# Both LayerNorms' 1/sqrt(var + eps) as exp(-ln(var + eps)/2) on ScalarE

## The diff under test

The first LayerNorm computes ln(var + eps) from PSUM on ScalarE and then exp(-0.5 of it), into a buffer that now has two halves; VectorE only multiplies. The second does the same for the 128x1 variance of a tile. The instruction that selects one table set stands at the start of ScalarE's program. VectorE's two reciprocals go, and in the routing loop its aggregation of the moments no longer stands behind one.

```diff
@@ -161,8 +161,7 @@
         x_sb = w[:, bias_words:bias_words + K_CHUNKS * GP * GROUPS_OF_IMAGES].rearrange("p (g c n) -> p g c n", c=K_CHUNKS, n=GP)
         squares = at([P, GT])
         spread = at([P, 2, GT])
-        inv = at([P, GT])
-        inv = at([P, GT])
+        inv = at([P, 2, GT])
         cb_f = at([HEADS, 2, GT])
         cb_r = at([HEADS, GT])
         cb_m = at([HEADS, GT])
...
@@ -573,11 +572,12 @@
         @block.scalar
         def _(act):
             s = nc.scalar
+            s.preload_act_table_set("natural_log_exp_and_others")
             act.wait_ge(S["embed_loaded"], 16)
             act.wait_ge(S["consts_made"], 1)
 
 
-            ahead_by_lag(act, {"spread_done": 1, "q_done": 2, "k_done": 2})
+            ahead_by_lag(act, {"inv_done": 1, "q_done": 2, "k_done": 2})
 
             def embed(i, r, known, n):
                 if live(known, 0, n):
...
@@ -588,7 +588,9 @@
                                  bias=wp[:, C_TOKB:C_TOKB + 1]).then_inc(S["h_placed"], 1)
                 if live(known, 1, n):
                     act.wait_ge(S["var_mm"], i + 1)
-                    s.activation(spread[:, 1 - r], bank[3][:, 0:GT], ACT.Sqrt, bias=eps[:, :]).then_inc(S["spread_done"], 1)
+                    s.activation(spread[:, 1 - r], bank[3][:, 0:GT], ACT.Ln, bias=eps[:, :]).then_inc(S["logged"], 1)
+                    act.wait_ge(S["logged"], i)
+                    s.activation(inv[:, 1 - r], spread[:, 1 - r], ACT.Exp, scale=-0.5).then_inc(S["inv_done"], 1)
                 if live(known, 2, n):
                     act.wait_ge(S["qk_mm"], i + 1)
                     s.activation(qT[:, ds((i - 2) * GT, GT)], bank[4][:, 0:GT], ACT.Copy, scale=SCALE
...
@@ -638,8 +640,10 @@
                         s.activation(h_tok[:, i], bank[i % 2][:, 0:P], ACT.Copy).then_inc(S["h_rowed"], 1)
                     if i0 <= i - 1 < i1:
                         act.wait_ge(S["moments_done"], i)
-                        s.activation(sd2[:, (i - 1) % 2:(i - 1) % 2 + 1], moments[:, (i - 1) % 2, 1:2], ACT.Sqrt,
-                                     bias=eps[:, :]).then_inc(S["sd_done"], 1)
+                        q = slice((i - 1) % 2, (i - 1) % 2 + 1)
+                        s.activation(sd2[:, q], moments[:, (i - 1) % 2, 1:2], ACT.Ln, bias=eps[:, :]).then_inc(S["logged"], 1)
+                        act.wait_ge(S["logged"], GROUPS_OF_IMAGES + i)
+                        s.activation(rstd2[:, q], sd2[:, q], ACT.Exp, scale=-0.5).then_inc(S["rstd_done"], 1)
                     if i0 <= i - 3 < i1:
                         act.wait_ge(S["logit_mm"], i - 2)
                         s.activation(logits[:, i - 3], bank[4 + (i - 3) % 2][:, 0:NG + EXPERTS], ACT.Copy
...
@@ -898,16 +902,12 @@
             v.memset(hT[:, T:TP], 0.0).then_inc(S["pads_done"], 1)
 
 
-            ahead_by_lag(dve, {"inv_done": 1, "xn_done": 1})
+            ahead_by_lag(dve, {"xn_done": 1})
 
             def embed(i, r, known, n):
                 if live(known, 1, n):
-                    dve.wait_ge(S["spread_done"], i + 1)
-
-                    dve.wait_ge(S["xn_done"], i)
-                    v.reciprocal(inv, spread[:, 1 - r]).then_inc(S["inv_done"], 1)
                     dve.wait_ge(S["inv_done"], i + 1)
-                    v.tensor_tensor(xnT[:, ds((i - 1) * GT, GT)], bank[2 - r][:, 0:GT], inv, ALU.mult
+                    v.tensor_tensor(xnT[:, ds((i - 1) * GT, GT)], bank[2 - r][:, 0:GT], inv[:, 1 - r], ALU.mult
                                     ).then_inc(S["xn_done"], 1)
             steps(dve, GROUPS_OF_IMAGES, 1, embed)
             dve.wait_ge(S["q_done"], GROUPS_OF_IMAGES + 2)
...
@@ -956,9 +956,6 @@
                         v.bn_stats(stats[:, r], h_tok[:, i]).then_inc(S["stat_done"], 1)
 
                         dve.wait_ge(S["stat_done"], i + 1)
-                    if i0 <= i - 1:
-                        dve.wait_ge(S["sd_done"], i)
-                        v.reciprocal(rstd2[:, q:q + 1], sd2[:, q:q + 1]).then_inc(S["rstd_done"], 1)
                     if i < i1:
                         v.bn_aggr(moments[:, r], stats[:, r]).then_inc(S["moments_done"], 1)
                     if i0 <= i - 1:
```

More of the change, by code:

```diff
@@ L258, in build @@
             identity_made consts_made pool_step cls_placed
-            embed_mm h_placed center_mm squared var_mm spread_done inv_done xn_done qk_mm q_done k_done
+            embed_mm h_placed center_mm squared var_mm logged inv_done xn_done qk_mm q_done k_done
             bias_scaled high_done high_left middle_done middle_left bias_split
@@ L262, in build @@
             probs_turned pT_done context_mm ctx_copied context_turned ctxT_done project_mm h_added pads_done
-            h_turned h_rowed stat_done moments_done sd_done rstd_done xn_rowed xn_turned xnT_done logit_mm logit_done
+            h_turned h_rowed stat_done moments_done rstd_done xn_rowed xn_turned xnT_done logit_mm logit_done
             route tables_made gap_ready exp_ready mask_ready rank_mm slots_ready dispatched_a dispatched_b ids_placed
```

## What the kernel has to compute

```python
def _layernorm(x, axis=-1, eps=1e-05):
    m = jnp.mean(x, axis=axis, keepdims=True)
    v = jnp.var(x, axis=axis, keepdims=True)
    return (x - m) / jnp.sqrt(v + eps)

# x (64, 3, 96, 96); 36 patches of 16 x 16 and a class token per image: 37 tokens, width 128
h = patches(x) @ tok_w.T + tok_b;  h = concat([cls_tok, h], axis=1)          # (64, 37, 128)
h = h + attention(_layernorm(h))   # 8 heads, one score matrix per head by `mixing`, softmax, value, Wd
# experts: top 2 of 8 groups, then top 2 of 8 experts in each, so 4 of 64 experts per token;
# softmax over the two best at each level gives their weights
h = h + experts(_layernorm(h))     # y = relu(x @ W1 + b1) @ W2 + b2, weighted and summed
```

## Where the time went without the edit

| what | value |
|---|---|
| median of 3 runs | 498.54 us (497.09 to 498.62) |
| the profiled execution's own time | 498.19 us |
| its span in the profile | 496.4 us |
| TensorE busy | 330.6 us, 67% of the span |
| VectorE busy | 307.3 us, 62% |
| GpSimd busy | 262.3 us, 53% |
| ScalarE busy | 208.0 us, 42% |
| ScalarE's table loads | 8 of 1.28 us (lines 586, 591, 628 once each, 641 and 654 three times each) |
| reciprocals of the embedding (line 908) | 8, 16.0 us in all |
| mean granted TensorE clock | 0.812 of full speed |

### Its profile

How to read it: one execution, slowest core, us unless ns; L and a number is a source line. 1 busy time by engine, 2 the same in 40 slices (tenths; PEclk the granted TensorE clock), 3 DMA queues, 4 the chain that set the end, 5 groups by cost and what they waited for, 6 DMA issues and landing times.

```text
span 496.4 us, 12549 instructions
## 1 busy us (share of the span) xinstructions
PE 330.6 (67%) x4129; PEld 232.8 (47%) x4129; DVE 307.3 (62%) x925; ACT 208.0 (42%) x758; POOL 262.3 (53%) x306
## 2 busy tenths in 40 slices
PE   3999789999985051261147639988978788798100
PEld 2666367777763031030024327666656666576000
DVE  0344456666654987969751128877877787887262
ACT  1344355555544052250013216765656566665100
POOL 5075774444400047477777506756566566667341
PEclk9999999999985555555555559999999999999655
DMA  8800019666500001011333352333332222321491
GB/s 332 299 6 4 3 44 363 207 207 217 171 1 0 0 29 50 31 49 54 86 99 98 79 206 61 81 83 85 83 82 78 70 80 76 84 66 36 133 301 56
DMA packets 41483, 50.74 MB, mean 102 GB/s; under 512 B 10797, under 2 KB 31186, under 8 KB 41424
## 3 DMA queue, kind: packets, MB, share of 16 engines
q1 hardware_dynamic: 35600, 40.19, 26.4%
q0 software_dynamic: 5824, 9.80, 6.0%
HBM read 36.67 MB, written 15.36 MB: 105 GB/s over the span
## 4 chain that ended last, share of the span: by engine, by line
SPq 37%; PE 28%; DVE 12%; issue 9%; DMA 4%; ACT 4%; POOL 3%; POOLq 0%; DVEq 0%; ACTq 0%
SPq L417 25%; SPq L324 7%; PE bank L712 5%; SPq L314 4%; DMA arena<-y_dram 3%; PE bank L760 3%; PE bank L812 3%; PE bank L768 3%; PE bank L782 3%; PE bank L796 3%; PE bank L790 3%; PE bank L774 1%; DVE arena L1010 1%; ACT arena L649 1%; DVE arena L1017 1%
## 5 line engine op out<-in xcount | busy, mean ns | idle before, releaser
L559 POOL DMA_INDIRECT y_dram<-arena x106 | 106.0, 1000 | 76.3 <-ACT arena L692 46.3
L682 ACT ACTIVATE arena<-bank,arena 128x64 f32<-128x64 f32 x318 | 76.5, 311 | 73.7 <-PE bank L870 73.4
L1134 DVE COPY arena<-w 128x514 f32 x212 | 87.2, 454 | 30.0 <-PE bank L882 17.4
L870 PE MATMUL bank<-arena 128*64 128x64 f32 x1696 | 73.9, 231 | 1.3 <-DVE arena L1138 1.2
L550 POOL DMA_INDIRECT x_dram<-arena x48 | 46.7, 973 | 42.7 <-DVE arena L1071 28.4
L870 PEld LDWEIGHTS bank<-arena 128*64 128x64 f32 x1696 | 59.2, 140 | 14.6 <-DVE arena L1138 2.1
L882 PE MATMUL bank<-arena 128*64 128x128 f32 x848 | 65.6, 276 | 0.2 <-ACT arena L682 0.2
L513 POOL TENSOR_TENSOR arena<-arena,wp 128x592 f32<-128x592 f32 x32 | 38.1, 1193 | 35.6 <-PE bank L774 35.5
L863 PE MATMUL bank<-ident,arena 128*128 128x128 f32 x106 | 35.2, 334 | 31.6 <-DMA arena<-x_dram 31.4
L882 PEld LDWEIGHTS bank<-arena 128*64 128x64 f32 x848 | 45.4, 139 | 0.5 <-ACT arena L682 0.5
L692 ACT ACTIVATE arena<-bank,arena 128x128 f32<-128x128 f32 x106 | 39.9, 376 | 0.9 <-PE bank L882 0.5
(11 more groups left out here) (171 smaller groups left out, 592.0 us busy)
## 6 DMA issues: line engine op xcount, KB each, us to landing
w<-w_in SPq DMA_DIRECT2D x32, 514.0 KB, 3.5
w<-patches_in SPq DMA_DIRECT2D x8, 864.0 KB, 5.4
arena<-x_dram SPq DMA_DIRECT2D x212, 32.5 KB
arena<-y_dram SPq DMA_DIRECT2D x18, 256.0 KB, 4.0
x_dram<-fill SPq DMA_DIRECT2D x65, 32.5 KB, 5.2
y_dram<-arena POOLq DMA_INDIRECT x106, 2.6
out<-arena SPq DMA_DIRECT2D x18, 64.0 KB, 3.5
x_dram<-arena POOLq DMA_INDIRECT x48, 2.4
```

Source lines behind the costliest of these rows:

```text
L559: g.indirect_dma_start(y_dram, bass.IndirectOffsetOnAxis(xg[:, slot, D:D + 1].bitcast(I32), 0), y_sb[:, slot], None, bounds_check=PICKED - ...
L682: last = s.activation(hidT[:, k % 2, half, x * HALF:(x + 1) * HALF], bank[2 + k % 2][:, col:col + HALF], ACT.Relu, bias=w_now[:, k % 3, x, ...
L870: last = t.matmul(out_[c * HALF:(c + 1) * HALF, col:col + HALF], w_now[:, k % 3, x, half * P + c * HALF:half * P + (c + 1) * HALF], xgT[:, ...
L1134: v.tensor_copy(w_now[:, j % 3, x], w[:, ds(e[x] * W_COLS, W_COLS)])
```

## Expected

TensorE was taken to bound the embedding loop's middle, with waits for normalization at its start, its end and the first routed tile; -0.35 - 0.7 - 0.9 + 0.3 made about -1.7 us, so 496.8 us, range 494.6 to 499.2.

## Measured

The edit saved 0.56% of the run time.

| | before | after |
|---|---|---|
| median of 22 runs each | 496.19 us (494.03 to 499.92) | 493.65 us (490.96 to 496.48) |
| the profiled execution's own time | 498.19 us | 492.07 us |
| its span | 496.4 us | 490.3 us |
| VectorE busy | 307.3 us | 289.3 us |
| ScalarE busy | 208.0 us | 205.3 us |

The ratio is 0.9944, 95% interval 0.9925 to 0.9963: the kernel became 1.8 to 3.7 us faster. The predicted gain, 1.7 us, is just short of that; the predicted time, 496.8 us, with its range from 494.6 us up, is above the 493.65 us measured. Two single executions of all those reported here, 517.07 us of the kernel before and 1,585.74 us of the kernel with the second LayerNorm alone changed, ran in a slow state and count in no ratio.

A forecast was written before the change was run, and what follows sets the result against it.

The forecast's parts named there:

- the first projections of the embedding loop: Embedding loop's start: with table load and reciprocal gone, product and TensorE idle come 0.3 to 0.4 us earlier.
- the first routed tile: Routing's start: the square root waits behind its table load after the moments are ready; gain 0.9 us.
- the steady part of the embedding loop: Middle of the embedding loop: TensorE bounds it, so shorter VectorE work there buys nothing.
- the end of the loop: Embedding loop's end: last projections start earlier but also wait for the previous group's key copy; gain 0.7 us.
- The later loads of the same kind: Later routing batches: their table loads run while VectorE still routes, so nothing comes back there.
- 0.3 us lost at the batches' first tiles: First tile of three batches: two 0.29 us activations replace one and a short reciprocal, 0.1 us longer each.
- the steady routed tiles: Steady routing tiles: one more 128x1 activation at 0.29 us just fits ScalarE's 0.39 us idle before the logits copy.
- The case that the prediction held against itself: Routing: the exponential's wait overflows ScalarE's idle, 19 tiles pay 0.2 us each, +3.8 us, near 500.6 us; chance of slower 0.10.

The follow-up runs named there:

- A second comparison: The whole change run again unaltered, 12 runs against 35 runs of the kernel before: 494.9 us, ratio 0.9965 (0.9941 to 0.9990).

## Afterwards

### Why the prediction was right about the places and wrong about the time

**The main cause.** The kernel became faster, ratio 0.9944 (0.9925 to 0.9963), because three waits became shorter. In the traces they are 0.44 us at the first projections of the embedding loop, 0.7 us at its last, and 0.94 us at the first routed tile (the first and the third because no table load is waited for any more, the second because the reciprocal is gone), 2.1 to 2.2 us in all up to the point where fill values are first written to the expert slots; what lies between the three places only moved ahead, but for 0.4 us at the attention's end that is taken up below. A second comparison, on another 12 runs, gave 0.9965 (0.9941 to 0.9990), which holds the 0.43% that 2.15 us make of 496 us. The first comparison's middle, 2.8 us, is more than that, but its interval reaches down to 1.8 us.

**Right: VectorE's 16 us of reciprocals buy only what was waited for.** The prediction gave the steady part of the embedding loop nothing, since TensorE sets its pace. With only the first LayerNorm changed, all 16 us are gone, and the path up to the filling of the expert slots is shorter by 1.19 us, at the loop's start and end. A rival view, that VectorE's relief speeds up the whole kernel, expected nearly the whole gain there, some 2.5 us or 0.5%; that kernel's measured ratio, 0.9991 (0.9966 to 1.0016), excludes a gain of 0.5%.

**Right: the end of the loop gains 0.7 us, not the reciprocal's 2 us.** From the last square root or logarithm to the last projections it took 3.10 us before and 2.46 after. The next wait in line was foreseen: the projections also need the key copy of the group before. After the change the profile names that copy as what ended the wait (0.91 us), though the normalized tokens were ready 0.97 us before the projections began.

**Right: the first routed tile waited for a table, not for arithmetic.** From its moments to its normalization it took 1.54 us before and 0.60 after. With square root and reciprocal kept, and only the table loaded earlier, in ScalarE's idle time behind the attention, it took 0.64 us. Moving the loads alone also gave the start of the loop its 0.43 us: the reciprocal then runs while TensorE is still embedding the third group. So about 1.35 us of the 2.15 us needed no logarithm at all; only the 0.7 us at the loop's end needed the reciprocal to go. The later loads of the same kind, in the second and third batch, were hidden behind VectorE's routing, and taking them away gave nothing: from the first normalization to the first fill of the expert slots it took 84.10 us before and 84.09 after.

**Wrong, a small term of the sum: 0.3 us lost at the batches' first tiles.** The prediction took the exponential on 128x1 at the square root's 0.29 us, which made the chain 0.1 us longer than square root and reciprocal. It takes 0.20 us, and the chain is no longer than before: 0.60 us from moments to normalization in the second batch, before 0.63. So the term measured nothing. With it at zero, the prediction's sum is 2.0 us, and the traces show 2.15.

**Right: the steady routed tiles.** The case that the prediction held against itself, that logarithm and exponential in a row do not fit into ScalarE's idle time and each of 19 tiles pays 0.2 us, did not come. ScalarE's idle time ahead of the logits copy shrank from 0.39 to 0.16 us, and the tiles kept their 1.28 us.

**Wrong: the level from which the sum was taken.** The 1.7 us were taken off 498.54 us, the median of three runs, and the range was drawn around 496.8 us. More runs of the same kernel before have a median of 496.19 us (22 runs) and 496.73 us (35 runs), so the level was about 2 us too high, more than the predicted gain. The same sum taken off 496.19 us gives 494.5 us, and the measured 493.65 us would have been within the width given. This is the step that failed: three single times, two of them 0.08 us apart, were read as a level, while single executions of one kernel lie up to 6 us apart. Even the 2.15 us of the traces, taken off the old level, would have given 496.4 us, and a range of the same width from 494.2 us up, still above the measured time. That two of the three were the second and third longest of the 22 was bad luck; to draw a narrow range around them was not.

**Where that spread lies.** Most of it shows in the expert stage, whose instructions are the same in all six traces (the kernel before, the change twice, and each of the three kernels with a part of it): from its first transposition to its last output copy it took 163.6 to 168.6 us, and the kernel before was caught in its longest and the kernel after in its shortest. So most of the 6.1 us between the two profiled executions is not shown to be the change; with the change run again, the stage took 167.4 us. Another part is the granted TensorE clock. Windows of 1 us at the attention's end (length, busy us of TensorE, weight loads, VectorE, ScalarE and GpSimd, then the granted clock, the share of the DMA engines and their GB/s), first the kernel before and then the kernel with only the second LayerNorm changed:

```profile
146.00:147.00 1.00, 0.98 (x18) 0.87 (x18) 0.29 (x1) 0.00 (x0) 0.00 (x0) 0.67 0.00 0
147.00:148.00 1.00, 0.36 (x5) 0.18 (x1) 0.50 (x2) 0.00 (x0) 0.00 (x0) 0.50 0.00 0
```

```profile
146.00:147.00 1.00, 0.55 (x18) 0.37 (x16) 0.66 (x3) 0.00 (x0) 0.00 (x0) 1.00 0.00 0
147.00:148.00 1.00, 0.40 (x2) 0.24 (x2) 0.13 (x1) 0.23 (x1) 0.00 (x0) 1.00 0.00 0
```

The clock falls from full speed (2.4 GHz) to half in the first, while TensorE is on the attention's last pairs, and stays up in the second until the attention is over. The attention's stretch is 86.89 and 86.22 us. Of its 32 updates of the token rows the first 31 stand within 0.02 us at the same place of the stretch in all six traces, so the whole difference lies behind the 31st, where the clock falls. Over the six traces the fall lay anywhere from 145.1 us to behind 149 us, in no order that follows the parts of the change. Hence the attention's stretch is left out where the parts are compared. But the two traces of the whole change agree (86.50 and 86.49 us), and there is only one trace of the kernel before: that its 0.4 us belong to chance and not to the change is not shown. With them the gain in the traces would be 2.5 us.

**What stays open.** The times of the single parts are not resolved: 0.9991 (0.9966 to 1.0016) with the first LayerNorm alone, 1.0002 (0.9977 to 1.0026) with the second alone, 0.9992 (0.9966 to 1.0018) with only the square root's loads moved ahead. The middles all fall short of what the traces would make of the time (0.24, 0.19 and 0.28%), each within its interval. The shares of the parts rest on the traces. Whether some of the gain lies in the expert stage can't be told either: its three times without the long reciprocals (163.6, 166.0 and 167.4 us) are all shorter than its three times with them (167.8, 167.9 and 168.6 us), though its instructions are the same and the last long reciprocal ends over 200 us before it. Six numbers split like this by chance once in 20 times, and there is one trace of each kernel, two of the changed one.

### What to carry to other kernels

Price a shorter engine chain only where another engine's wait ends with it, and look for the next wait in line behind it: here that turned a 2 us reciprocal into 0.7 us. A table switch cost time here only where the engine had no idle time ahead of the activation that needed it; before rewriting the arithmetic, try loading the table earlier. And take the level from as many runs as the spread asks for: with single times 5 us apart, a change of 2 us is seen in the stretches of a trace long before it is seen in medians of a few runs.

### What the runs showed of the hardware

- A switch of tables stood between two activations at 1.28 us and little more: the copy ahead of the first routed tile's load ended at 151.61 us, the load ran from 151.62 to 152.90, and the square root started at 152.92. The Trainium skill ("ScalarE: Activation LUTs", section "What ACT_TABLE_LOAD costs") gives about 1283 ns for the load, which agrees with the 1283 ns here, and some 1380 ns of draining on top, of which these rows show nothing; the measurement decides.
- On 128x1 an exponential with a constant scale took 203 ns, a logarithm 287 ns and a square root 288 ns, both with a bias from memory. What makes the difference was not tried.
- An activation that waits for the one ahead of it on ScalarE started 0.04 us after that had ended (150.75 + 0.29 to 151.08).
